# Four tiles of the first pass carry the maxima of the next phase, the turn of group 0 moves into tile 7, and the index loads move back

## The chip, the cores and the metric

One core of a Trainium2 chip runs the whole program. The metric is the device time of one execution in microseconds; lower is better. The engines are TensorE (PE, with its weight loads PEld), VectorE (DVE), ScalarE (ACT), GpSimd (POOL) and SyncE (SP). SP issues most of the transfers from its own queue (SPq), ScalarE a few from its own (ACTq).

## The reference

The input x has 4 sequences of 1024 tokens and 256 columns. After a layer norm, attention with 16 heads of 16 columns and a feed-forward block whose weights come out of a table of 16 values are both added to x.

```
xn = layernorm(x)
q, k, v = xn @ Wq, xn @ Wk, xn @ Wv            # 16 heads of 16 columns
scores = where(causal, q k^T, -inf) / sqrt(16)
ctx = softmax(scores) v
attn = ctx @ Wo + bo
gate, up = xn @ lut[gate_idx]^T, xn @ lut[up_idx]^T     # 688 columns
ffn = (silu(gate) * up) @ lut[down_idx]^T
out = x + attn + ffn
```

Products run in a 32-bit format of reduced precision; the kernel splits each operand into a high and a low half and adds three products.

## The kernel before, in words

The program has three phases. The first pass goes over 8 tiles of 512 tokens (NT = 8, two tiles for each sequence; tile n uses buffers u = n % 2). The second phase goes over 16 groups of 4 heads of one sequence (scores, exponentials, products with v). The third works out the feed-forward block and the output.

In a tile of the first pass TensorE (`project`, from L536) makes four blocks of q and k (w = 0 to 3, six products of 512 columns each), turns the next tile's normalised x with the identity matrix, and makes v in four parts. ScalarE (`split_tile`, L804) first waits until the stores of the tile two before, which used the same buffers, have landed (L805), then issues the load of x for two tiles ahead (L813), copies the high half of each block (`part_hi`), the turned x (`high`, then `keep_turned` for the copy to be stored, which waits at L839 for the same buffer's last store) and last v. VectorE normalises the next tile, takes the low halves (`part_lo`, L938) and the statistics. SP stores what the tile made (`store_tile`, L389): the turned x (xt, 512 KB), four times 512 KB of parts, and v (512 KB). Each store waits for the engine that makes it, in order.

A softmax needs the maximum of each row of scores. So for each group there are 20 "beats" of maxima (NMP = 20): in a beat TensorE makes score blocks (L616, with a causal mask, L602) and VectorE takes their maxima (`pair_max`, L986). Then the maxima are negated (`combine`), turned by TensorE (`turn_max`, L695), split into two rows by VectorE (`split_max`) and placed by four small transfers as two additional rows of the stack qst (`place_max`, L413). The scores proper (L627) then come out with the maximum already taken off, and ScalarE takes the exponential (L867). Beats need the group's stacks qst and kst, which SP loads from the stored parts by 12 transfers (`load_group`, L400).

In before the beats of group 0 lie in the last three tiles, seven to a tile (MIXED = 3, `project_mixed` on TensorE, `split_mixed` on VectorE); tiles 0 to 4 are plain. A mixed tile keeps q and k blocks in the banks that hold the turned x and v, so its first product waits for `keep_turned` of its own x (L572). Behind tile 7 come the first six beats of group 1 (HEAD = 6) alone, with the turn of group 0 behind the second of them. Then group 0 begins; its first score waits for its placed maxima (L662). In a group the order of beats, scores and values is a fixed list (`group_steps`); the six last beats in it are those of the group after next.

The stacks of group 0 are loaded by SP ahead of tile 3's stores (n == TPB + 1, L427), with a wait until the stores of tiles 0 and 1 have landed; those of group 1 ahead of tile 5's (n == NT - MIXED). The table's indices are loaded by SP at the start, by ten transfers (L382 to L386). GpSimd turns them into weights (L1143, 48 lookups) from the end of the last normalisation on, until wf_hi (L1150), for which SP waits near the end of the second phase (L470). Before its first exponential ScalarE waits until all stores of the first pass have landed (L851 to L854), since the exponentials overwrite those buffers.

Of the kernel before, what the change touches and what calls it, by code (L numbers as in the profile page):

```python
# [21 lines left out]
F32 = mybir.dt.float32  # L22
# [3 lines left out]
ALU = mybir.AluOpType  # L26
# [3 lines left out]
P = 128  # L30
# [146 lines left out]
def build(nc, x, wq, wk, wv, wo, bo, lut, gate_idx_t, up_idx_t, down_idx_t, out):  # L177
    with ExitStack() as ctx:
# [176 lines left out]


        @block.sync
        def _(sp):
# [17 lines left out]
            sp.wait_ge(idx_cleared, 1)  # L376
            gu_idx = idx[:, 0:GU_COLS].rearrange("p (c t n) -> p c t n", c=KC, n=P)
            for side, t in ((0, gate_idx_t), (1, up_idx_t)):
                for c in range(KC):
                    rows = t[c * P:(c + 1) * P]  # L380
                    whole = rows[:, 0:MT * P].rearrange("p (m n) -> p m n", n=P)
                    sp.dma_start(gu_idx[:, c, side:2 * MT:2, :], whole).then_inc(idx_landed, 16)  # L382
                    sp.dma_start(gu_idx[:, c, 2 * MT, 64 * side:64 * side + MR], rows[:, MT * P:]).then_inc(idx_landed, 16)
            dn_idx = idx[:, GU_COLS:].rearrange("p (m n) -> p m n", n=D)
            sp.dma_start(dn_idx[:, 0:MT], down_idx_t[0:MT * P].rearrange("(m p) n -> p m n", p=P)).then_inc(idx_landed, 16)
            sp.dma_start(dn_idx[0:MR, MT], down_idx_t[MT * P:]).then_inc(idx_landed, 16)  # L386


            def store_tile(t, u, n):  # L389
                sp.wait_ge(xt_out, n + 1)  # L390
                sp.dma_start(xt_d[n], xt[u][:]).then_inc(xt_stored[u], 16)
                for w in range(4):
                    sp.wait_ge(part_lo_done, after(part_lo_done, 4 * n + w + 1))
                    rows = qk_d[w // 2, :, bass.ds(t * D + (w % 2) * P, P), u * TOK:(u + 1) * TOK]
                    sp.dma_start(rows.rearrange("k p s -> p k s"), parts[u][:, w].bitcast(F32)).then_inc(qk_stored[u], 16)
                sp.wait_ge(v_out, after(v_out, n + 1))
                rows = v_d[bass.ds(t * GPB, GPB), u].rearrange("g p n -> p g n")
                sp.dma_start(rows, v_sb[u][:].rearrange("p g k d h -> p g (k d h)")).then_inc(v_stored[u], 16)

            def load_group(r, g):  # L400
# [12 lines left out]
            def place_max(r, g):  # L413
                sp.wait_ge(mx_split, g + 1)
                for p in range(PAIR):
                    for k in range(MROWS):
                        at = p * HALF + KROWS + k
                        dst = qst[r][at:at + 1].bitcast(F32).rearrange("o h (i q) -> o (h i) q", q=P)
                        src = mx_turned[p * PAIR * QB:(p + 1) * PAIR * QB, k].bitcast(F32)
                        sp.dma_start(dst, src).then_inc(max_landed[r], 16)  # L420

# [93 lines left out]
        def _(pe):  # L515
# [42 lines left out]
            def project_mixed(n, u, more):  # L558
# [3 lines left out]
                def first_beat():  # L562
                    i = next(beats)
                    if i is not None:
                        if i == 0:

                            pe.wait_ge(part_lo_done, after(part_lo_done, 4 * n))
                        beat((0, 0, 0, i), None)

# [3 lines left out]
                for w in range(4):  # L573
# [224 lines left out]
        def _(act):  # L798
# [108 lines left out]
        def _(dve):  # L907
# [32 lines left out]
            def split_tile(t, u, n):  # L940
# [8 lines left out]
                aggregate(u)  # L949

            def split_mixed(t, u, n, more, more2):

                beats = iter(mixed_beats(n))

                def first_max():
                    i = next(beats)
                    if i is not None:
                        pair_max(0, 0, i)

# [8 lines left out]
                part_lo(n, u, 3)  # L968
                first_max()
                if more2:  # L970
                    statistics(t + 1, u)
# [35 lines left out]
            for n in range(NT - MIXED, NT):  # L1007
                split_mixed(n // TPB, n % TPB, n, n + 1 < NT, n + 2 < NT)
            combine(0, 0)


            def split_max(t, r, g, bank):

                turned_mx = bank[0:HG * QB, 0:P]
                dve.wait_ge(mx_turn, g + 1)
                before = max_landed[(r - 1) % RING3]
                dve.wait_ge(before, after(before, (t + 1 if r else t) * PAIR * MROWS * 16))
                nc.vector.tensor_copy(mx_turned[:, 0], turned_mx).then_inc(mx_hi_done, 1)
                dve.wait_ge(mx_hi_done, g + 1)
                nc.vector.tensor_tensor(mx_turned[:, 1], turned_mx, mx_turned[:, 0], ALU.subtract).then_inc(mx_split, 1)  # L1020

            def maxima(t, r, g, bank=None):

                for i in range(NMP):
                    if i == 1 and not (isinstance(g, int) and g == 0):
                        split_max(t if r else t - 1, (r - 1) % RING3, g - 1, bank or score_bank(r - 2, TURN_UNIT))
                    pair_max(r, g, i)
                combine(r, g)

            maxima(0, 1, 1, ps_s[0])  # L1030
            phase2_groups(maxima, 2, NG)
# [173 lines left out]
```

## Time and profile before

| what | value |
|---|---|
| median of three runs | 794.22 us (793.99 to 801.0) |
| the profiled execution | 795.94 us, span 794.2 us |
| TensorE busy | 724.3 us (91%) |
| VectorE, ScalarE, GpSimd busy | 535.6, 439.6, 489.1 us |
| mean granted clock of TensorE | 0.985 |
| transfers | 93.42 MB, 118 GB/s in the mean |

The times in the rows below are microseconds from the span's start. A row of the timeline gives start, duration, engine, line, operation, output and input, how many instructions were merged, and in brackets the idle time ahead of it with what ended it. A window's row gives the length, each engine's busy time, TensorE's granted clock (1.00 is 2.4 GHz, 0.50 is 1.2), the busy share of the 16 transfer engines and what they moved.

### The profile page before, as it was taken

What the parts mean: (1) busy time and instruction counts of PE and PEld (TensorE: products, weight loads), DVE (VectorE), ACT (ScalarE), POOL (GpSimd) and SP (SyncE); (2) the same over time, 40 slices, a digit from 0 to 9 for tenths busy, and PEclk for the clock granted to TensorE, in tenths of its full rate; (3) what the DMA queues carried; (4) which work ended last, traced back from release to release, by engine and by line L of the source; (5) the groups of instructions that cost most, each with busy time, mean ns of one, the idle gap of its engine ahead of it and who ended that gap; (6) DMA issues with size and microseconds to landing.
All of it is one profiled execution on the core that took longest, in us unless ns stands there. A gap on an engine that the chain in (4) does not pass through costs nothing.

```text
span 794.2 us, 16148 instructions
## 1 busy us (share of the span) xinstructions
PE 724.3 (91%) x6240; PEld 477.7 (60%) x6240; DVE 535.6 (67%) x654; ACT 439.6 (55%) x798; POOL 489.1 (62%) x188
## 2 busy tenths in 40 slices
PE   3998989898898899899889899898999999999998
PEld 2886655444444444444444444443478988998897
DVE  4677886787777777778778777778026564456443
ACT  2664425667667667666667766767932333224312
POOL 2530799999999999999999998000026433143300
PEclk9999985999999999999999999999999999999999
DMA  7999985426516515625724733600064224422300
GB/s 228 322 336 373 357 255 67 67 58 120 83 50 113 107 41 98 108 48 90 122 44 81 121 53 72 120 30 29 35 188 128 94 78 135 129 67 80 126 26 26
DMA packets 69712, 93.42 MB, mean 118 GB/s; under 512 B 24288, under 2 KB 47120, under 8 KB 69648
## 3 DMA queue, kind: packets, MB, share of 16 engines
q1 hardware_dynamic: 66480, 89.41, 45.2%
q10 hardware_dynamic: 3168, 3.15, 1.4%
q8 instruction: 42, 0.69, 0.4%
q14 instruction: 22, 0.18, 0.1%
HBM read 53.90 MB, written 38.01 MB: 116 GB/s over the span
## 4 chain that ended last, share of the span: by engine, by line
PE 76%; ACT 8%; DVE 7%; DMA 5%; issue 2%; SPq 1%; POOL 0%; DVEq 0%; ACTq 0%; POOLq 0%
PE ps L522 30%; PE ps L709 18%; PE ps L616 16%; ACT ering L867 7%; PE ps L627 6%; PE ps L602 5%; DVE mx L986 5%; DMA qk_parts<-parts 2%; DMA xin<-in_L_attn_x 1%; DMA w_raw<-in_L_attn_Wo 1%; SPq L406 1%; PE ps L695 0%; DVE parts L938 0%; PE ps L533 0%; DVE xn L928 0%
## 5 line engine op out<-in xcount | busy, mean ns | idle before, releaser
L986 DVE TENSOR_REDUCE mx<-ps 128x2 f32<-128x1024 f32 (+2 forms) x320 | 350.6, 1116 | 99.3 <-PE ps L602 54.4
L867 ACT ACTIVATE ering<-ps 128x512 f32<-128x512 f32 x576 | 307.0, 614 | 143.9 <-PE ps L602 110.8
L616 PE MATMUL ps<-kst,qst 48*128 48x512 f32 (+3 forms) x768 | 234.8, 409 | 47.2 <-ACT ering L867 29.6
L1143 POOL TENSOR_SCALAR lut_tmp<-idx,lut_b 128x1408 f32<-128x1408 int32 (+1 forms) x45 | 232.5, 5167 | 4.6
L616 PEld LDWEIGHTS ps<-kst,qst 48*128 48x128 f32 x768 | 113.3, 189 | 185.9 <-DVE mx L986 68.6
L627 PE MATMUL ps<-qst,kst 50*128 50x512 f32 (+3 forms) x768 | 222.5, 394 | 0.8 <-ACT ering L867 0.8
L709 PE MATMUL ps<-ering,vg 128*32 128x512 f32 (+3 forms) x1536 | 163.5, 514 | 1.0 <-ACT ctx_sb L873 0.5
L1145 POOL TENSOR_TENSOR wf<-wf,lut_tmp 128x1408 f32<-128x1408 f32 (+1 forms) x45 | 147.7, 3283 | 3.8
L627 PEld LDWEIGHTS ps<-qst,kst 50*128 50x128 f32 x768 | 113.1, 190 | 9.5 <-ACT ering L867 7.4
L885 ACT ACTIVATE gated<-ps 128x512 f32<-128x512 f32 (+1 forms) x48 | 28.6, 596 | 116.7 <-PE ps L522 116.7
L1041 DVE TENSOR_TENSOR hid<-ps,gated 128x512 f32<-128x512 f32 x40 | 27.7, 692 | 81.1 <-ACT gated L885 80.9
L522 PE MATMUL ps<-xth,wf_lo 128*128 128x512 f32 x176 | 69.9, 397 | 0.0
L522 PE MATMUL ps<-xtl,wf_hi 128*128 128x512 f32 x176 | 69.8, 396 | 0.0
L522 PE MATMUL ps<-xth,wf_hi 128*128 128x512 f32 x176 | 68.7, 390 | 1.1 <-ACT ctx_sb L873 1.1
L1167 POOL TENSOR_TENSOR cx<-cx,per_sum 128x1024 f32<-128x1024 f32 x8 | 19.5, 2441 | 74.3 <-DMA per_sum<-one_over_sums 74.2
L709 PEld LDWEIGHTS ps<-ering,vg 128*32 128x32 f32 x1536 | 44.8, 145 | 31.5 <-issue 16.5
L602 PE MATMUL ps<-mask_qk,ident_b 64*128 64x128 bf16 (+2 forms) x768 | 59.5, 226 | 0.0
L1154 POOL CAST xth<-xt 128x1024 fp32r<-128x1024 f32 x8 | 9.3, 1164 | 73.6 <-DMA xt<-xn_turned 73.6
L522 PE MATMUL ps<-wf_lo,hid_hi 128*128 128x256 f32 x192 | 54.2, 282 | 0.0
L522 PE MATMUL ps<-wf_hi,hid_hi 128*128 128x256 f32 x192 | 54.0, 281 | 0.0
L522 PE MATMUL ps<-wf_hi,hid_lo 128*128 128x256 f32 x192 | 53.8, 280 | 0.0
L1048 DVE TENSOR_TENSOR hid_lo<-hid,hid_hi 128x512 fp32r<-128x512 f32 (+1 forms) x48 | 46.9, 978 | 7.9 <-ACT hid_hi L898 7.3
(84 smaller groups left out, 946.9 us busy)
## 6 DMA issues: line engine op xcount, KB each, us to landing
qk_parts<-parts SPq DMA_DIRECT2D x32, 512.0 KB, 7.9
qst<-qk_parts SPq DMA_DIRECT2D x96, 128.0 KB, 4.3
kst<-qk_parts SPq DMA_DIRECT2D x96, 128.0 KB, 6.7
context<-ctx_sb SPq DMA_DIRECT2D x16, 512.0 KB, 6.4
xn_turned<-xt SPq DMA_DIRECT2D x8, 512.0 KB, 8.3
v_rows<-v_sb SPq DMA_DIRECT2D x8, 512.0 KB, 6.9
vg<-v_rows SPq DMA_DIRECT2D x32, 128.0 KB, 6.0
xt<-xn_turned SPq DMA_DIRECT2D x8, 512.0 KB, 3.4
```

The lines of the kernel that those rows point to most:

```text
L522: mm = nc.tensor.matmul(dst, left, right, start=start and i == 0, stop=stop and i == n - 1)
L602: return nc.tensor.matmul(dst[:, :, c0:c1], ident_b[rows, slot], moving, start=False, stop=bool(half), skip_group_check=True)
L616: return nc.tensor.matmul(ps_m[i % MBANKS][:, p, o * w:(o + 1) * w], qst[r][rows, heads[o] // PAIR, qb * P:(qb + 1) * P], kst[r][rows, hea ...
L627: return nc.tensor.matmul(unit_bank(r, g, u)[:, col:col + w], kst[r][rows, h // PAIR, j * P:(j + 1) * P], qst[r][rows, h // PAIR, q0:q0 + ...
L709: mm = nc.tensor.matmul(ps_cx[32 * h:32 * h + 2 * DH, q0 % 512:q0 % 512 + w], vg[r][:, j, :, h], e, start=v in (0, HALVES[0] + 1), stop=v ...
L867: nc.scalar.activation(ering[:, u % ERING], unit_bank(r, g, u), ACT.Exp, scale=SCALE).then_inc(exp_done, 1)
L885: nc.scalar.activation(gated[m % 2][0:rows], ps_gu[m % 2][0:rows, 0], ACT.Silu).then_inc(gated_done, 1)
L986: nc.vector.tensor_reduce(dst, ps_m[i % MBANKS][:, :, 0:n * w].rearrange("p e (h k) -> p e h k", k=w), AX.X, ALU.max).then_inc(reduced, 1)
L1041: nc.vector.tensor_tensor(hid[m % 2][:], ps_gu[m % 2][:, 1], gated[m % 2][:], ALU.mult).then_inc(hid_done, 1)
L1048: nc.vector.tensor_tensor(hid_lo[0:rows, m], hid[m % 2][0:rows], hid_hi[0:rows, m], ALU.subtract).then_inc(hid_lo_done, 1)
L1143: then(nc.gpsimd.tensor_scalar(dst, idx[:, c0:c1], float(v), lut_b[:, v:v + 1], ALU.is_equal, ALU.mult))
L1145: then(nc.gpsimd.tensor_tensor(wf[:, c0:c1], wf[:, c0:c1], picked, ALU.add))
```

## The change

- MIXED goes from 3 to 4: tiles 4 to 7 are mixed. Their beats are the 20 of group 0 and then the six of group 1 (HEAD): tile 4 has 0 to 6, tile 5 has 7 to 13, tile 6 has 14 to 19 and the first of group 1, tile 7 the other five. No beats stand alone behind tile 7.
- `combine` for group 0 follows its last beat, in tile 6. The turn of group 0 stands in tile 7, behind the q and k products; `split_max` follows the fourth low half there.
- The four transfers of group 0's maxima are issued by ScalarE behind tile 7's copies of v, not by SP behind all stores.
- SP loads the stacks of group 0 ahead of tile 2's stores, and those of group 1 ahead of tile 4's. The ten index loads stand ahead of tile 7's stores.

```diff
-MIXED = 3
+MIXED = 4
-assert MIXED * TILE_BEATS >= NMP and NT - MIXED >= TPB
+assert MIXED * TILE_BEATS >= NMP + HEAD and NT - MIXED >= TPB
 def mixed_beats(n):
     at = (n - NT + MIXED) * TILE_BEATS
-    return [i if 0 <= i < NMP else None for i in range(at, at + TILE_BEATS)]
+    beats = [(0, i) for i in range(NMP)] + [(1, i) for i in range(HEAD)]
+    return [beats[i] if i < len(beats) else None for i in range(at, at + TILE_BEATS)]
...
+        def move_max(eng, r, g):
+            eng.wait_ge(mx_split, g + 1)
+            for p in range(PAIR):
+                for k in range(MROWS):
...
+                    eng.dma_start(dst, src).then_inc(max_landed[r], 16)
...
             for n in range(NT):
-                if n == TPB + 1:
+                if n == TPB:
                     for u in range(TPB):
                         sp.wait_ge(qk_stored[u], after(qk_stored[u], 4 * 16))
                         sp.wait_ge(v_stored[u], after(v_stored[u], 16))
...
                     load_group(0, 0)
+                if n == NT - 1:
+                    load_indices()
                 if n == NT - MIXED:
...
             load_values(1, 1)
-            place_max(0, 0)
...
                     project_qk(n, u, w)
                     first_beat()
+                if not more:
+                    pe.wait_ge(part_lo_done, after(part_lo_done, 4 * n + 1))
+                    turn_max(0, ps_s[0])
...
-            for i in range(HEAD):
-                beat((0, 1, 1, i), None)
-                if i == 1:
-                    pe.wait_ge(v_out, after(v_out, NT))
-                    pe.wait_ge(part_lo_done, after(part_lo_done, 4 * NT))
-                    turn_max(0, ps_s[0])
+            pe.wait_ge(v_out, after(v_out, NT))
+            pe.wait_ge(part_lo_done, after(part_lo_done, 4 * NT))
...
             for n in range(NT):
                 split_tile(n // TPB, n % TPB, n, n + 1 < NT, n + 2 < NT)
+            move_max(act, 0, 0)
```

On SP the program's order from tile 1's stores to tile 3's was this (xn_turned is xt's place in memory, qst and kst are stacks, the parts carry buffer 90 for even tiles and 91 for odd ones):

```order
28 L391 DMA xn_turned<-xt_89 128x1024
29 L395 DMA qk_parts<-parts_91 128x2x512 x4
30 L398 DMA v_rows<-v_sb_93 128x4x256
31 L391 DMA xn_turned<-xt_88 128x1024
32 L395 DMA qk_parts<-parts_90 128x2x512 x4
33 L398 DMA v_rows<-v_sb_92 128x4x256
34 L406 DMA qst_66<-qk_parts 16x2x1024 x6
35 L406 DMA kst_63<-qk_parts 16x2x1024 x6
36 L391 DMA xn_turned<-xt_89 128x1024
```

and on SP it is now, from the same stores of tile 1 on:

```order
18 L397 DMA xn_turned<-xt_89 128x1024
19 L401 DMA qk_parts<-parts_91 128x2x512 x4
20 L404 DMA v_rows<-v_sb_93 128x4x256
21 L426 DMA qst_66<-qk_parts 16x2x1024 x6
22 L426 DMA kst_63<-qk_parts 16x2x1024 x6
23 L397 DMA xn_turned<-xt_88 128x1024
24 L401 DMA qk_parts<-parts_90 128x2x512 x4
25 L404 DMA v_rows<-v_sb_92 128x4x256
```

The twelve loads moved ahead of the six stores of tile 2, and with them the wait for the landing of tile 1's stores.

Further down on SP, from the stores of tile 6 (buffers 88, 90, 92) to those of tile 7, the ten index loads now stand between:

```order
40 L404 DMA v_rows<-v_sb_92 128x4x256
41 L414 DMA idx<-in_L_ffn_gate_idx 128x5x128
...
50 L418 DMA idx<-in_L_ffn_down_idx 48x256
51 L397 DMA xn_turned<-xt_89 128x1024
52 L401 DMA qk_parts<-parts_91 128x2x512 x4
53 L404 DMA v_rows<-v_sb_93 128x4x256
54 L430 DMA vg_70<-v_rows 128x4x64 x2
55 L426 DMA qst_68<-qk_parts 16x2x1024 x6
```

Before, they stood at the head of the queue, and the four transfers of the maxima (qst_66<-mx_turned) stood behind the two loads of vg_70; these four are on ScalarE's queue now.

On TensorE the end of tile 7 (the last products of v) and the beats of group 1 (kst_64) up to group 0's first scores (qst_66 on the left) were:

```order
433 L522 MATMUL ps<-w_hi,xtl_87 128x256
434 L616 MATMUL ps<-kst_63,qst_66 128x512 x2
...
440 L616 MATMUL ps<-kst_64,qst_67 128x256 x4
441 L602 MATMUL ps<-mask_qk,ident_b 128x2x128 x2
442 L602 MATMUL ps<-mask_qk,ident_b 128x2x64 x2
443 L695 MATMUL ps<-ident,neg_mx 32x128
444 L616 MATMUL ps<-kst_64,qst_67 128x384 x2
...
456 L616 MATMUL ps<-kst_64,qst_67 128x512
457 L627 MATMUL ps<-qst_66,kst_63 128x512
```

and TensorE's order there is now, from the turn on:

```order
428 L714 MATMUL ps<-ident,neg_mx 32x128
429 L537 MATMUL ps<-w_hi,xth_85 128x256
...
441 L635 MATMUL ps<-kst_64,qst_67 128x512 x2
442 L621 MATMUL ps<-mask_qk,ident_b 128x128 x2
443 L621 MATMUL ps<-mask_qk,ident_b 128x64 x2
...
455 L537 MATMUL ps<-w_hi,xtl_87 128x256
456 L635 MATMUL ps<-kst_64,qst_67 128x512
457 L646 MATMUL ps<-qst_66,kst_63 128x512
```

The turn moved ahead of the products of v, the sixth beat lies between them, and group 0's first scores (with a beat of group 1 that goes with them in both) follow the last product of v directly.

## Rows read from the trace of the kernel before

**Rows 1.** Windows of 10 us (columns as told above, in that order).
```profile
30.00:40.00 10.00, 10.00 (x61) 8.70 (x59) 7.38 (x21) 6.35 (x11) 5.34 (x5) 1.00 1.06 378
...
120.00:130.00 10.00, 9.34 (x62) 5.83 (x64) 5.95 (x6) 4.84 (x10) 9.74 (x3) 0.50 0.92 119
```

**Rows 2.** Windows of tiles 5, 6 and 7 and of the beats behind them.
```profile
66.00:80.96 14.96, 14.44 (x99) 10.19 (x99) 12.06 (x25) 6.28 (x11) 1.21 (x2) 1.00 1.06 385
80.96:96.08 15.12, 14.14 (x85) 9.77 (x83) 14.41 (x24) 6.27 (x11) 11.07 (x4) 1.00 1.06 349
96.08:108.40 12.32, 12.32 (x76) 8.68 (x76) 9.21 (x10) 4.31 (x9) 11.95 (x5) 1.00 1.02 391
108.40:116.15 7.75, 4.88 (x49) 2.65 (x47) 7.17 (x10) 1.70 (x4) 7.67 (x2) 0.72 0.47 130
```

**Rows 3.** Timeline of SP's queue in the first pass.
```profile
10.05 0.59 SPq L382 DMA_DIRECT2D idx<-in_L_ffn_gate_idx  x1
...
48.19 3.88 SPq L406 DMA_DIRECT2D qst<-qk_parts  x6
...
55.86 0.42 SPq L391 DMA_DIRECT2D xn_turned<-xt  x1
...
97.79 0.36 SPq L398 DMA_DIRECT2D v_rows<-v_sb  x1
...
112.17 2.61 SPq L420 DMA_DIRECT2D qst<-mx_turned  x4
```

**Rows 4.** The store of tile 1's v, by its tile: issue and landing.
```profile
L398 SPq DMA_DIRECT2D v_rows<-v_sb x1: 360/360/360, 38.3 to 38.3; - x1
...
DMA to landing us min/median/max: 6.8/6.8/6.8
```

**Rows 5.** The twelve stack loads of group 2, by their tiles: issues, landing of kst's.
```profile
L406 SPq DMA_DIRECT2D qst<-qk_parts x6: 371/423/424, 115.0 to 117.3; - x6
...
L406 SPq DMA_DIRECT2D kst<-qk_parts x6: 423/423/424, 117.8 to 120.1; - x6
...
DMA to landing us min/median/max: 6.1/7.6/8.9
```

**Rows 6.** The last of the ten index loads, by its tile, and the landing times.
```profile
L386 SPq DMA_DIRECT2D idx<-in_L_ffn_down_idx x1: 605/605/605, 14.9 to 14.9; - x1
...
DMA to landing us min/median/max: 3.0/3.6/6.1
```

**Rows 7.** The store of tile 7's v (and a load behind it), by tile.
```profile
L398 SPq DMA_DIRECT2D v_rows<-v_sb x1: 359/359/359, 110.1 to 110.1; - x1
...
DMA to landing us min/median/max: 3.5/3.7/3.8
```

**Rows 8.** The chain of waits: start, us, what. The last parts of tile 3.
```profile
58.41 11.64 DMA qk_parts<-parts
```

**Rows 9.** Timeline of ScalarE: tile 5's turned x, tile 7's v, first exponentials.
```profile
64.85 1.01 ACT L841 COPY xt<-ps 128x1024 f32<-128x1024 f32 x1 [2.72 <-DMA xn_turned<-xt]
...
108.12 1.98 ACT L827 COPY v_sb<-ps 128x256 f32<-128x256 f32 x4 [3.60 <-PE ps L522]
...
117.75 1.09 ACT L867 ACTIVATE ering<-ps 128x512 f32<-128x512 f32 x2 [7.65 <-PE ps L602]
```

**Rows 10.** Timeline of TensorE: first scores of groups 0, 1 and 2.
```profile
116.15 1.19 PE L627 MATMUL ps<-qst,kst 50*128 50x512 f32 x2
...
150.42 0.72 PE L627 MATMUL ps<-qst,kst 50*128 50x512 f32 x2
...
179.48 0.72 PE L627 MATMUL ps<-qst,kst 50*128 50x512 f32 x2
```

**Rows 11.** Timelines of GpSimd and SP: first lookup, wf_hi, and what follows it.
```profile
86.12 5.04 POOL L1143 TENSOR_SCALAR wf<-idx,lut_b 128x1408 f32<-128x1408 int32 x1 [1.60 <-DVE xn L928]
...
490.48 3.81 POOL L1150 CAST wf_hi<-wf 128x4352 fp32r<-128x4352 f32 x1
...
523.61 0.58 SPq L471 DMA_DIRECT2D xt<-xn_turned  x1
```

More of the change, by code:

```diff
@@ L157, in context_out_before @@
     return at[-1], at[0]
-MIXED = 3
+MIXED = 4
 TILE_BEATS = 7
-assert MIXED * TILE_BEATS >= NMP and NT - MIXED >= TPB
+assert MIXED * TILE_BEATS >= NMP + HEAD and NT - MIXED >= TPB
 def mixed_beats(n):
     at = (n - NT + MIXED) * TILE_BEATS
-    return [i if 0 <= i < NMP else None for i in range(at, at + TILE_BEATS)]
+    beats = [(0, i) for i in range(NMP)] + [(1, i) for i in range(HEAD)]
+    return [beats[i] if i < len(beats) else None for i in range(at, at + TILE_BEATS)]
+TURN_PLACE = 3
+assert mixed_beats(NT - 1)[0:2] == [(1, 0), (1, 1)] or mixed_beats(NT - 2)[-1] == (1, 0)
 STEPS = group_steps()
@@ L354, in phase2_groups @@
                 body(g // RING3, g % RING3, g)
+        def move_max(eng, r, g):
+            eng.wait_ge(mx_split, g + 1)
+            for p in range(PAIR):
+                for k in range(MROWS):
+                    at = p * HALF + KROWS + k
+                    dst = qst[r][at:at + 1].bitcast(F32).rearrange("o h (i q) -> o (h i) q", q=P)
+                    src = mx_turned[p * PAIR * QB:(p + 1) * PAIR * QB, k].bitcast(F32)
+                    eng.dma_start(dst, src).then_inc(max_landed[r], 16)
         @block.sync
@@ L375, in _ @@
                 sp.dma_start(t[HALF:P, 1], t[0:HALF, 0]).then_inc(halves_swapped, 16)
[L376 to L386, printed above, removed]
             def store_tile(t, u, n):
@@ L398, in store_tile, with load_indices @@
                 sp.dma_start(rows, v_sb[u][:].rearrange("p g k d h -> p g (k d h)")).then_inc(v_stored[u], 16)
+            def load_indices():
+                sp.wait_ge(idx_cleared, 1)
+                gu_idx = idx[:, 0:GU_COLS].rearrange("p (c t n) -> p c t n", c=KC, n=P)
+                for side, t in ((0, gate_idx_t), (1, up_idx_t)):
+                    for c in range(KC):
+                        rows = t[c * P:(c + 1) * P]
+                        whole = rows[:, 0:MT * P].rearrange("p (m n) -> p m n", n=P)
+                        sp.dma_start(gu_idx[:, c, side:2 * MT:2, :], whole).then_inc(idx_landed, 16)
+                        sp.dma_start(gu_idx[:, c, 2 * MT, 64 * side:64 * side + MR], rows[:, MT * P:]).then_inc(idx_landed, 16)
+                dn_idx = idx[:, GU_COLS:].rearrange("p (m n) -> p m n", n=D)
+                sp.dma_start(dn_idx[:, 0:MT], down_idx_t[0:MT * P].rearrange("(m p) n -> p m n", p=P)).then_inc(idx_landed, 16)
+                sp.dma_start(dn_idx[0:MR, MT], down_idx_t[MT * P:]).then_inc(idx_landed, 16)
             def load_group(r, g):
@@ L413, in place_max @@
             def place_max(r, g):
[L414 to L420, printed above, removed]
+                move_max(sp, r, g)
             def store_context(g):
@@ L562, in first_beat @@
                 def first_beat():
-                    i = next(beats)
-                    if i is not None:
-                        if i == 0:
+                    which = next(beats)
+                    if which is not None:
+                        g, i = which
+                        if (g, i) == (0, 0):
                             pe.wait_ge(part_lo_done, after(part_lo_done, 4 * n))
-                        beat((0, 0, 0, i), None)
+                        beat((0, g, g, i), None)
                 pe.wait_ge(xtl_done, n + 1)
@@ L949, in split_tile, with split_max @@
                 aggregate(u)
+            def split_max(t, r, g, bank):
+                turned_mx = bank[0:HG * QB, 0:P]
+                dve.wait_ge(mx_turn, g + 1)
+                before = max_landed[(r - 1) % RING3]
+                dve.wait_ge(before, after(before, (t + 1 if r else t) * PAIR * MROWS * 16))
+                nc.vector.tensor_copy(mx_turned[:, 0], turned_mx).then_inc(mx_hi_done, 1)
+                dve.wait_ge(mx_hi_done, g + 1)
+                nc.vector.tensor_tensor(mx_turned[:, 1], turned_mx, mx_turned[:, 0], ALU.subtract).then_inc(mx_split, 1)
             def split_mixed(t, u, n, more, more2):
@@ L955, in first_max @@
                 def first_max():
-                    i = next(beats)
-                    if i is not None:
-                        pair_max(0, 0, i)
+                    which = next(beats)
+                    if which is not None:
+                        g, i = which
+                        pair_max(g, g, i)
+                        if (g, i) == (0, NMP - 1):
+                            combine(0, 0)
                 if more:
@@ L969, in split_mixed @@
                 first_max()
+                if not more:
+                    split_max(0, 0, 0, ps_s[0])
                 if more2:
@@ L1008, in _, with maxima @@
                 split_mixed(n // TPB, n % TPB, n, n + 1 < NT, n + 2 < NT)
[L1009 to L1026, printed above, removed]
+            def maxima(t, r, g, begun=0):
+                for i in range(begun, NMP):
+                    if i == 1:
+                        split_max(t if r else t - 1, (r - 1) % RING3, g - 1, score_bank(r - 2, TURN_UNIT))
                     pair_max(r, g, i)
                 combine(r, g)
-            maxima(0, 1, 1, ps_s[0])
+            maxima(0, 1, 1, HEAD)
             phase2_groups(maxima, 2, NG)
```

## The prediction

> **What bounds the kernel now.** The change touches only the first pass (eight tiles of projections, 0 to 110 us) and the start of group 0, so I read that stretch alone, in this order: engine use in windows, the SP queue in order of time, the landings of single transfers, the chain of waits, and last the rows of ScalarE and TensorE where they wait. The reader should see three things.
>
> First, from 30 us on the transfers are saturated: 378 GB/s at a DMA share above 1 [rows 1], 349 to 391 in the tiles that follow [rows 2], and a 512 KB store that lands 3.7 us after its issue in a quiet queue (110.1) takes 6.8 us at 38.3 [rows 4, 7]. Stores are not free here, because tile n+2 reuses the buffers of tile n: ScalarE may write tile 5's parts only when tile 3's have landed, and may keep tile 5's turned x only when tile 3's is stored. Before tile 5 both waits show: the turned copy starts at 64.85, 2.72 us late, behind the store of xt, and the last store of the parts lands at 58.41 + 11.64 = 70.05, which is on the chain [rows 8, 9]. They are late for one reason: SP issued twelve stack loads of group 0 from 48.19 on, ahead of tile 3's stores (first one at 55.86) [rows 3].
>
> Second, a tile with maxima between its products lasts 14.96 and 15.12 us (tiles 5 and 6) and TensorE is busy 14.4 and 14.1 of it; tile 7, which turns no next tile, is busy throughout [rows 2]. So the mixed tiles are near what TensorE can do.
>
> Third, after tile 7 come six beats of group 1 alone. There TensorE is busy 4.88 of 7.75 us, and the granted clock falls to 0.72 in the mean [rows 2], then to 0.50 for 120 to 130 us [rows 1], that is 1.2 GHz of 2.4. Group 0's first score comes at 116.15, its first exponential at 117.75 [rows 9, 10]. From first score to first score group 0 takes 150.42 - 116.15 = 34.27 us, group 1 takes 179.48 - 150.42 = 29.06 [rows 10]: the low clock costs group 0 about 5.2 us.
>
> Everything after the first exponential is the same program in both kernels, so the question is when that exponential starts and at which clock.
>
> **The change, part by part.** All times are from the span's start.
>
> *Group 0's loads one tile earlier.* SP now waits, ahead of tile 2's stores, until tile 1's have landed: the last, of v, is issued at 38.3 and takes 6.8, so SP stands until 45.1 [rows 4]. Queued behind that wait are the twelve loads and then tile 2's six stores, which before were issued from 38.7 on without a wait. When does tile 2's xt land? Before, the same sequence took 64.85 - 48.19 = 16.66 us from first load to landed xt [rows 3, 9], with a full queue ahead of it; the full queue is worth 6.8 - 3.7 = 3.1 us [rows 4, 7], which leaves 13.6 as the lower bound, 58.7. In a quiet queue twelve such loads take from 115.0 to 120.1 + 8.9 = 129.0, which is 14.0 [rows 5], so 59.1 before xt can follow. Upper bound: all of 16.66, at 61.75. I take 59.5, by the quiet loads, since the queue will have drained. The parts land 70.05 - 64.85 = 5.2 later, at 64.7. So tile 4 gets both waits that tile 5 has now, and tile 5 starts 66.00 - 64.85 = 1.15 us after its xt lands: tile 4 will start near 60.65.
>
> *Tile 4 gets maxima.* From there tile 4 is what tile 5 was (beats 0 to 6, the same two waits, x for two tiles ahead again issued late), moved by 60.65 - 66.00 = -5.35. Tile 5 then is what tile 6 was, so tile 6 starts at 96.08 - 5.35 = 90.7. One mixed tile more at 15.0 (mean of the two) puts tile 7's start at 105.8. Tile 7 holds five beats between its products as before (the sixth lay behind them), and the turn, a single transpose that I cost at nothing: were it to wait for DVE, five beats' work still covers it. From tile 7's start to the store of its v is 110.1 - 96.08 = 14.0, of which ScalarE's copies are 1.98 [rows 2, 7, 9]. So TensorE ends the products at 117.8, v is copied and its store issued at 119.8.
>
> *The six beats of group 1.* Their 7.75 us stretch [rows 2] goes; that is the gain, already in the sum, since group 0 now may follow directly. What takes its place is a wait for group 0's maxima.
>
> *Maxima placed by ScalarE.* DVE splits them inside tile 7, but ScalarE issues the four transfers behind its wait for tile 7's v products, at 117.8. Before, SP issued them at 112.17 and the first score followed at 116.15, 3.98 later [rows 3, 10]. So the first score comes at 121.8 and its exponential 1.6 us later [rows 9, 10], at 123.4. Queued behind the four on ScalarE are only the exponentials. Group 0's first beat waits for these rows ahead of every matmul in it, so TensorE stands idle from 117.8 to 121.8, with nothing else to do.
>
> *Indices late.* Removing ten loads (128 x 4352 words, 2.2 MB) from the start gains nothing: they have landed by 21.0 [rows 6], before the saturated stretch, and the first engine that waits for a transfer behind them is ScalarE ahead of tile 5 [rows 9]. Put before tile 7's stores, they are in front of what the exponentials wait for: ScalarE waits for all stores of tile 7, as the exponentials overwrite those buffers. SP gets there when tile 6's v is stored, 97.79 + 0.36 - 96.08 = 2.07 after tile 7's start [rows 2, 3], at 107.9. Before, they took from 10.05 to 14.9 + 6.1 = 21.0, that is 10.9 [rows 3, 6], with about 1 MB of other transfers among them. If they take all of that, the queue is free at 118.8, and tile 7's 3.1 MB at 391 GB/s (the rate of tile 7's window [rows 2]) take 8.0: landed at 126.8. If they hide wholly, v lands 119.8 + 3.7 = 123.5. The truth lies between; nearer the lower, because the index loads shared the engines when they were measured. I take 124.2. GpSimd starts its 48 lookups when the indices are there, at up to 118.8 against 86.12 before, 32.7 later. Its wf_hi then ends at 494.3 + 32.7 = 527.0, and SP asks for it at 523.61 plus the shift of about 6.4: hidden, by 3 us [rows 11]. SP's own needs behind that wait come later still.
>
> **The sum.** First exponential at 124.2 instead of 117.75: +6.4 us, and group 0 at the low clock as before, 0. Against the profiled execution's 795.94 (span 794.2) that makes 802.3. That execution lies 1.72 above the median of the three runs, 794.22, so on the median: **800.6 us**.
>
> The clock is where a rule and this trace can be weighed. The trace shows the clock falling in the one stretch of the pass where TensorE was idle for 2.87 of 7.75 us, while it stood at 1.00 through the tiles before, idle for at most 0.98 of 15.12 [rows 2]. The Trainium skill (TensorE: Matmul & The Clock Gate, "Why this matters for your kernels") says to leave no idle gaps of some microseconds between bursts of matmuls, or the clock goes back to half. It speaks against this change, since 4 us of idle now stand ahead of group 0. By it the sum stays as it is; if the clock held, 5.2 us would come off.
>
> **The rivals.**
>
> *A. The clock holds (or comes back early).* For it: the beats now lie among dense products, and the thin stretch that preceded the fall is gone. Against it: the idle time of 4 us ahead of group 0 is longer than all that the beats leave now. Price: 800.6 - 5.2 = 795.4. It decides once the idle stretch ahead of group 0 is well under the 2.87 us of now.
>
> *B. The stores land late.* Loads at their upper bound (+2.25, tile 2's xt at 61.75) and the indices in full in front of tile 7's stores (126.8, +2.6): 805.5. For it: the parts' store already takes 11.64 us under such a backlog [rows 8], and the small transfers of the maxima could wait as well. Against: the queue is nearly drained at both places. It is slower by over 1% from +8 us on.
>
> *C. Faster.* The loads do not hold tile 2's xt: issued over 55.86 - 48.19 = 7.7 us [rows 3], xt lands 3.7 later, at 56.5, 3.0 earlier than I say; the first exponential follows the maxima at 120.4, and the clock holds. 794.22 + (120.4 - 117.75) - 5.2 = 791.7. Against it: the twelve loads alone take 14 us, not 7.7, however they are issued [rows 5].
>
> A rule that could soften B: DMA: Bandwidth & Descriptors ("Queues, rings and completion order") of the Trainium skill says that each transfer engine takes turns between the queues of different issuers, so the maxima on ScalarE's queue need not stand behind SP's stores. By that rule the 3.98 holds; no row here shows small transfers of ScalarE.
>
> **How the numbers follow.** My forecast (+2 to +8) 0.55, A 0.12, B 0.25, C 0.08, of which 0.04 goes beyond 1%. The range reaches from between C and A to B's time: 793 to 806. A measurement of this kernel can tell about 1%, so that is the bound of the classes: faster by over 1% (under 786.3) 0.04, slower (over 802.2) 0.25, within 0.71.
>
> **What would show it.** Tile 4's first product near 60.6 behind ScalarE's late copy of xt; the stack loads on SP from 45; tile 7's start near 106; TensorE idle some 4 us ahead of group 0's first score; the first exponential released by tile 7's stores, near 124; a granted clock of 0.5 through most of group 0; the phases behind unchanged in length. It is wrong if tile 4 starts near 55 without a wait, if the clock stays at 1, or if SP's wait for wf_hi shows up near 525.

## The result and the profile after

The changed kernel takes 806.32 us (median of 4 runs, 805.89 to 806.9), the kernel before 794.87 (median of 4): a ratio of 1.0142 with an interval of 1.0112 to 1.0172. It is slower by 1.4%, by 11.45 us. The forecast was 800.6 with a range of 793 to 806 and "within 1%" as the likeliest class; the measured time lies 0.3 us above the range and in the class slower.

| what | before | after |
|---|---|---|
| profiled execution (span) | 795.94 (794.2) | 805.89 (804.1) |
| TensorE busy | 724.3 (91%) | 724.6 (90%) |
| mean granted clock | 0.985 | 0.981 |
| TensorE's first score of group 0 | 116.15 | 126.81 |
| first exponential | 117.75 | 128.42 |

TensorE does the same work, so the ten microseconds between the two profiled executions are idle time or low clock. The first score of group 0 is 10.66 later and the two spans differ by 9.9: all of the loss is there before group 0 begins. TensorE's waits in that stretch are two (line of TensorE, what it waited for: us in total, times, longest):

```profile
PE ps L635 <- DMA qst<-mx_turned: 9.1, 1, 9.1
PE ps L537 <- ACT xt L857: 7.3, 1, 7.3
```

Windows of the same stretch: the wait ahead of tile 4, tiles 4 to 7, the wait ahead of group 0, and group 0 up to group 1's first score (length, busy times of PE, PEld, DVE, ACT, POOL, granted clock, DMA share, GB/s):

```profile
54.55:61.83 7.28, 0.01 (x2) 0.03 (x1) 2.36 (x9) 1.16 (x2) 1.21 (x2) 0.73 1.01 272
61.83:77.42 15.59, 15.59 (x99) 11.10 (x99) 10.19 (x15) 6.42 (x11) 0.00 (x0) 0.91 1.06 382
77.42:91.37 13.95, 13.95 (x83) 9.76 (x83) 13.59 (x25) 6.27 (x11) 1.21 (x2) 1.00 1.06 347
91.37:105.44 14.07, 14.07 (x94) 9.99 (x93) 13.65 (x22) 6.51 (x12) 1.21 (x2) 1.00 1.04 402
105.44:117.70 12.26, 12.24 (x83) 8.74 (x81) 9.05 (x12) 3.82 (x8) 0.00 (x0) 1.00 0.85 255
117.70:126.81 9.11, 0.00 (x0) 0.03 (x1) 0.00 (x0) 1.97 (x4) 8.18 (x2) 0.78 0.97 345
126.81:161.12 34.31, 32.02 (x257) 16.63 (x257) 22.52 (x23) 19.51 (x37) 33.57 (x9) 0.71 0.36 56
```

Against [rows 2]: the mixed tiles are now full (13.95 of 13.95, 14.07 of 14.07), and the thin stretch of beats (4.88 of 7.75) is gone. In its place stand two stretches in which TensorE does nothing. Group 0 takes 34.31, as before (34.27, [rows 10]).

The chain of waits in order of time (start, us, what) shows what each idle stretch hangs on:

```profile
38.04 6.56 DMA v_rows<-v_sb
50.31 10.34 DMA xn_turned<-xt
60.67 1.02 ACT xt L857
...
117.72 0.61 ACT v_sb L843
...
121.00 5.56 DMA qst<-mx_turned
126.81 0.76 PE ps L635
128.42 0.61 ACT ering L885
```

The first stretch is tile 1's v store, then the twelve loads, then tile 2's store of the turned x, which lands 10.34 after its issue. The second is the last of the four transfers of the maxima: 5.56 from issue to landing. ScalarE's timeline has their four issues:

```profile
60.67 1.01 ACT L857 COPY xt<-ps 128x1024 f32<-128x1024 f32 x1 [8.32 <-DMA xn_turned<-xt]
...
117.73 0.60 ACTq L372 DMA_DIRECT2D qst<-mx_turned  x1
...
118.37 1.26 ACTq L372 DMA_DIRECT2D qst<-mx_turned  x1
...
119.66 2.64 ACTq L372 DMA_DIRECT2D qst<-mx_turned  x2
128.42 1.08 ACT L885 ACTIVATE ering<-ps 128x512 f32<-128x512 f32 x2 [8.73 <-PE ps L621]
```

Before, the four were issued in 2.61 and the first score came 1.37 after the last issue's end [rows 3, 10]. Now issuing takes 117.73 to 122.30, that is 4.57, and the score comes 4.51 later: 9.08 for what was 3.98. Both halves grew, the issues and the landings. The landings of the four by their tile, in the kernel before and now:

```profile
DMA to landing us min/median/max: 1.9/2.0/2.4
```

```profile
DMA to landing us min/median/max: 5.6/5.7/6.1
```

SP's timeline shows what the transfer engines were busy with: the ten index loads and behind them all of tile 7's stores.

```profile
44.81 2.66 SPq L426 DMA_DIRECT2D qst<-qk_parts  x6
...
107.34 0.51 SPq L414 DMA_DIRECT2D idx<-in_L_ffn_gate_idx  x1
...
112.69 0.52 SPq L418 DMA_DIRECT2D idx<-in_L_ffn_down_idx  x1
113.25 0.42 SPq L397 DMA_DIRECT2D xn_turned<-xt  x1
113.72 4.25 SPq L401 DMA_DIRECT2D qk_parts<-parts  x4
119.71 0.36 SPq L404 DMA_DIRECT2D v_rows<-v_sb  x1
```

By tile, the landing of that last store of v, 3.5 to 3.8 in [rows 7], is now (us min/median/max):

```profile
DMA to landing us min/median/max: 6.8/6.8/6.8
```

GpSimd's timeline shows the indices themselves: it waits for them until 118.53 and still ends wf_hi at 523.22 + 3.82 = 527.04, while SP asks for it at 534.18.

```profile
118.53 5.04 POOL L1163 TENSOR_SCALAR wf<-idx,lut_b 128x1408 f32<-128x1408 int32 x1 [24.57 <-DMA idx<-in_L_ffn_down_idx]
...
523.22 3.82 POOL L1170 CAST wf_hi<-wf 128x4352 fp32r<-128x4352 f32 x1
```

### The profile page after: what moved, and what is told of

It reads as the page before. It is cut to its first block, busy times and chain, and to the rows that moved or that the text cites. A ratio compares the mean times of both kernels' runs of the same rounds, so it can differ in the third digit from the quotient of the medians.

```text
span 804.1 us, 16148 instructions
## 1 busy us (share of the span) xinstructions
PE 724.6 (90%) x6240; PEld 478.0 (59%) x6240; DVE 535.5 (67%) x654; ACT 440.3 (55%) x798; POOL 490.6 (61%) x188
## 4 chain that ended last, share of the span: by engine, by line
PE 80%; ACT 8%; DVE 5%; DMA 3%; issue 2%; SPq 1%; ACTq 0%; DVEq 0%
PE ps L537 34%; PE ps L728 18%; PE ps L635 17%; ACT ering L885 7%; PE ps L621 6%; PE ps L646 5%; DVE mx L1019 5%; DMA xn_turned<-xt 1%; DMA v_rows<-v_sb 1%; DMA qst<-mx_turned 1%; DMA w_raw<-in_L_attn_Wo 1%; SPq L426 1%; PE ps L548 1%; PE ps L714 0%; ACT v_sb L843 0%
## 5 line engine op out<-in xcount | busy, mean ns | idle before, releaser
L885 ACT ACTIVATE ering<-ps 128x512 f32<-128x512 f32 x576 | 307.0, 612 | 144.7 <-PE ps L621 111.9
L621 PE MATMUL ps<-mask_kq,ident_b 64*128 64x128 bf16 (+2 forms) x640 | 52.0, 234 | 0.0
```

The lines of the kernel that those rows point to most:

```text
L621: return nc.tensor.matmul(dst[:, :, c0:c1], ident_b[rows, slot], moving, start=False, stop=bool(half), skip_group_check=True)
L885: nc.scalar.activation(ering[:, u % ERING], unit_bank(r, g, u), ACT.Exp, scale=SCALE).then_inc(exp_done, 1)
```

## The experiments

Each ratio is to the kernel before in the same round, which took 796.62 us beside the first four experiments, 794.3 beside the next four and 794.8 beside the last two. So times of different rounds are compared by their ratios.

**Theory.** Two causes, both transfers. The stack loads, one tile earlier, hold tile 2's stores and so tile 4 (7.3 us). The four small transfers of the maxima share the transfer engines with the index loads and tile 7's stores, all issued just ahead of them (9.1 us instead of 4). The low clock in group 0 is unchanged. **Rivals:** ScalarE as the issuer is what makes the maxima slow; the idle stretch ahead of group 0 makes the clock fall, and so costs twice.

### The index loads back at the start

```diff
+            load_indices()
             for n in range(NT):
...
-                if n == NT - 1:
-                    load_indices()
```

> The changed kernel with the ten index loads back at the head of SP's queue, nothing else. Theory 'backlog' (the four transfers of group 0's maxima take 8.8 us from first issue to landing because the index loads push 3 MB of tile 7's stores into the same moment): they take some 4 us again, the first score comes near 121.8 instead of 126.8, the time falls by about 5 us to 801. Rival 'issuer' (ScalarE's queue is slow for them whatever else moves): first score stays at 126 to 127, the time falls by less than 1 us. Tile 4 starts at 61.8 under both.

Measured: 805.42 us, ratio 1.0114 (1.0082 to 1.0146). The four transfers of the maxima, by their tile, then windows of the wait ahead of group 0, and of group 0:

```profile
L372 ACTq DMA_DIRECT2D qst<-mx_turned x4: 599/607/611, 117.6 to 119.5; - x4
...
DMA to landing us min/median/max: 1.9/1.9/3.5
```

```profile
117.55:123.22 5.67, 0.00 (x0) 0.03 (x1) 0.00 (x0) 1.95 (x4) 5.59 (x2) 0.77 0.53 139
123.22:155.43 32.21, 29.95 (x259) 16.04 (x259) 22.50 (x23) 19.45 (x37) 31.55 (x8) 0.78 0.40 60
```

The wait falls from 9.1 to 5.67 and the transfer engines are half empty in it (share 0.53 for 0.97). So 3.4 of the 5.1 us by which the wait was longer than forecast were the indices. The issuer and the place are the same as in the changed kernel, yet the issues take 0.60 us each again and most of the four land in 1.9, as in the kernel before: ScalarE's queue is not slow by itself. The other 1.7 are left; the longest landing, 3.5 for 2.4 at most, falls beside the store of v. That this store is the cause was not tried. Group 0 is 2.1 shorter, at a mean clock of 0.78 for 0.71. In the time, where 5 us were expected, little of this is seen: the interval overlaps that of the changed kernel, and this run's profiled execution has two later groups that lasted 31 us instead of 29 (last section).

### The stack loads back ahead of tile 3's stores

```diff
-                if n == TPB:
+                if n == TPB + 1:
                     for u in range(TPB):
```

> The changed kernel with group 0's twelve stack loads back ahead of tile 3's stores (as in the kernel before), maxima still in four tiles. Theory 'loads': tile 4's first product comes at 54.6 without the 7.3 us wait, but its first beat then waits for the stacks until about 62 to 63, against 64.7 in the changed kernel; so the first score moves up by 1 to 2 us only, time 804 to 805. Rival 'order' (the wait for tile 2's stores is what costs, not the loads as such): tile 4's gain is kept whole, 5 to 7 us, time 799 to 801.

Measured: 806.81 us, ratio 1.0125 (1.0106 to 1.0143). TensorE's waits:

```profile
PE ps L635 <- DMA qst<-mx_turned: 9.0, 1, 9.0
PE ps L635 <- issue: 6.9, 1, 6.9
```

Tile 4 no longer waits for its turned x, but its first beat waits 6.9 (55.22 to 62.08). The profile names no releaser there ("issue"); what the program waits for at that beat is the stacks. The first score comes at 126.06, only 0.75 earlier, and the time lies above the expected 804 to 805. The idle time only moves: with seven beats in tile 4, the twelve loads are late in either place.

### The maxima placed by SyncE

```diff
                 store_tile(n // TPB, n % TPB, n)
+            place_max(0, 0)
             load_values(1, 1)
...
-            move_max(act, 0, 0)
```

> The changed kernel with the four transfers of group 0's maxima on SP's queue, behind tile 7's last store and ahead of the loads of v, instead of on ScalarE's. Theory 'backlog, first in first out': they are issued from 120.1 and stand behind all of tile 7's stores, landing near 128, first score 1 to 2 us later than 126.8, time 807 to 808. Rival 'issuer': SP issues them at 0.59 us each and they land within 4 us, first score near 124.5, time 804.

Measured: 807.13 us, ratio 1.0132 (1.0115 to 1.0149). SP issues the four from 121.07 on, behind the store of v, and TensorE's wait is

```profile
PE ps L636 <- DMA qst<-mx_turned: 9.3, 1, 9.3
```

The first score comes at 127.91, 1.1 later than with ScalarE. But this execution was already 0.95 behind when ScalarE copied tile 7's v (117.72 in the changed kernel):

```profile
118.67 1.96 ACT L844 COPY v_sb<-ps 128x256 f32<-128x256 f32 x4 [3.72 <-PE ps L538]
```

Counted from there, TensorE waits 9.3 instead of 9.1. So the rival falls, as in the first experiment: the issuer is not what makes them slow, and a queue of their own, with an issue that starts at the end of the products and not 2.4 us behind it, saves only 0.2 us.

### The late indices alone, in the kernel before

```diff
             for n in range(NT):
+                if n == NT - 1:
+                    load_indices()
```

The ten loads at the head of SP's queue go; nothing else changes.

> The kernel before with one part of the change: the ten index loads ahead of tile 7's stores. Theory 'backlog': the maxima there are issued by SP behind tile 7's stores, which now come some 5 us later and behind 2.2 MB; the beats of group 1 cover until 116.15, so only what lands later than that shows: first score 117 to 120, time 796 to 799. Rival 'no cost where beats cover it': 795, as before.

Measured: 801.56 us, ratio 1.0065 (1.0041 to 1.0089). In the kernel before, with its beats as cover, the late indices alone delay group 0's first score from 116.15 to 120.47 (timeline of TensorE):

```profile
120.47 0.76 PE L618 MATMUL ps<-kst,qst 48*128 48x512 f32 x1 [6.87 <-issue]
```

This part of the change, priced in the prediction at under 1 us (124.2 for 123.4), costs 4.3 us at the first score by itself. The time, 4.9 above the kernel before in this round, lies above the expected 796 to 799, but not all of it is shown to be the indices': at group 1's turn 2.2 us are left (144.7 for 142.5), and this profiled execution has two later groups of 31 us instead of 29.

### Half of the stack loads issued by ScalarE

This run and all that follow have the indices at the start, as the first experiment.

```diff
+                        if g == 0 and which == 1:
+                            continue
...
+                if n == TPB + 1:
+                    act.wait_ge(qk_stored[0], after(qk_stored[0], 4 * 16))
...
+                            nc.scalar.dma_start(kst[0][at:at + DH].bitcast(F32), rows[p]).then_inc(stacks_landed[0], 16)
```

> e1 (indices first) with group 0's six loads of kst issued by ScalarE at the head of tile 3, while SP issues the six of qst. Theory 'one queue' (the twelve loads write 16 rows each and run one behind the other in SP's queue; on two queues they overlap): the loads are done near 53 instead of 58, tile 2's xt lands 5 us earlier, the idle 7.1 us ahead of tile 4 shrink to 1 to 3 and the first score comes 4 to 6 us earlier than e1's 123.2: time 799 to 801. Rival 'bandwidth' (the transfer engines are saturated by these loads however they are queued): idle stays at 6 to 7, time as e1, 805.

Measured: 803.68 us, ratio 1.0154 (1.0112 to 1.0196). The timelines of SP and ScalarE:

```profile
46.79 0.42 SPq L397 DMA_DIRECT2D xn_turned<-xt  x1
```

```profile
57.83 1.01 ACT L866 COPY xt<-ps 128x1024 f32<-128x1024 f32 x1 [6.28 <-DMA xn_turned<-xt]
```

Half of the loads no longer stand ahead of tile 2's store of xt in SP's queue. It is issued 2.8 us earlier than in the first experiment (49.55), and the copy that waits for it starts 1.6 earlier (59.44), 11.0 after the issue for 9.9: the store's issue moved, but its landing became slower. TensorE still waits 5.2 ahead of tile 4 and 1.6 at the first beat, together the 6 to 7 of the rival, and the first score comes at 124.97, 1.75 later than in the first experiment instead of 4 to 6 earlier.

### The turn at the head of tile 7

```diff
+                if not more:
+                    pe.wait_ge(v_out, after(v_out, n))
+                    turn_max(0, ps_qk[n][3])
...
+                    if n == NT - 1 and w == 0:
+                        move_max(sp, 0, 0)
...
-            move_max(act, 0, 0)
+            act.wait_ge(qk_stored[0], after(qk_stored[0], B * 4 * 16))
```

ScalarE's waits for tile 7's last stores and TensorE's wait for the copies of v also move to where those buffers are first overwritten.

> e1 with the turn of group 0 at the head of tile 7 (in the bank of its last block), the maxima split ahead of its low halves and placed by SP behind the first of its stores; TensorE waits for v's copies only at the third score, ScalarE only for the stores whose buffers the exponentials take. Theory 'late maxima': the 5.7 us of idle ahead of group 0 go, first score 117.5 to 118, first exponential near 119.7; the clock then holds, so group 0 takes 21 us from first score to turn instead of 24.3: time 796 to 798. If the clock falls all the same: 800. Rival 'the stores or v's copies decide': first exponential stays at 123 or later, time 803 to 805.

Measured: 797.82 us, ratio 1.0063 (1.0038 to 1.0089). TensorE's waits:

```profile
PE ps L538 <- ACT xt L861: 7.4, 1, 7.4
PE ps L719 <- ACT v_sb L847: 1.7, 1, 1.7
PE ps L638 <- DVE mx L1024: 1.3, 1, 1.3
```

Windows of tile 7 up to the first score, and of group 0:

```profile
106.35:121.81 15.46, 13.74 (x82) 9.65 (x82) 9.24 (x12) 3.81 (x8) 15.09 (x5) 0.89 0.56 206
121.81:153.91 32.10, 28.56 (x260) 15.37 (x259) 22.51 (x23) 21.24 (x41) 31.36 (x9) 0.84 0.50 85
```

No wait for the maxima is left; they land while TensorE still multiplies. The loss is 0.6% for 1.1%, inside the expected time, but not on the expected path. The first score comes at 121.81 and not at 117.5 to 118: the turn now waits 1.7 for tile 6's copies of v and a beat 1.3 for VectorE, and tile 7 lasts 15.46 up to the score, at a mean clock of 0.89. In group 0 the clock falls here too (0.84). Group 1's first score is only 1.5 us earlier than in the first experiment (153.91 for 155.43); the rest of the difference between the two spans lies behind it, where the first experiment's execution has its two longer groups. The loads' 7.4 us of idle time remain.

### Both of these together

> e5 and e6 together. If both theories hold, the gains add up: first score near 112.5, clock at 1 through group 0, time 790 to 793, under the 795 to 797 of the kernel before. If loads are a matter of bandwidth: as e6.

Measured: 800.82 us, ratio 1.0092 (1.0058 to 1.0126), no better than the turn alone: here TensorE waits for the turned x of tile 4 for 9.6 us, and the first score comes at 123.31. Splitting the loads between two queues is no cure.

### The wait ahead of group 0 filled with products

```diff
-            pe.wait_ge(v_out, after(v_out, NT))
             pe.wait_ge(part_lo_done, after(part_lo_done, 4 * NT))
+            for i in range(24):
+                nc.tensor.matmul(ps_s[1], w_hi[:, 0, 0, 0:P], xth[1][:, 0], start=True, stop=True, skip_group_check=True)
+            pe.wait_ge(v_out, after(v_out, NT))
```

> e1 with 24 products of 512 columns that nothing reads (5.6 us) in the idle stretch of TensorE ahead of group 0. Added work, so the output is the same. Theory 'clock' (group 0 is long because the clock falls in that stretch): the granted clock stays at 1, group 0 takes 21.2 us from first score to turn instead of e1's 24.3, time 802. Rival 'start' (group 0 is long because its exponentials start late against the scores, not because of the clock): 24 us stay, time 805.

Measured: 802.68 us, ratio 1.0116 (1.0085 to 1.0146), that of the first experiment (1.0114). Windows of the fill, of group 0's start, of the low clock, and of all of group 0:

```profile
118.43:124.13 5.70, 5.70 (x26) 4.31 (x25) 0.00 (x0) 2.03 (x4) 5.54 (x2) 1.00 0.48 131
124.13:128.44 4.31, 3.28 (x36) 2.04 (x35) 3.06 (x3) 2.69 (x6) 4.21 (x2) 1.00 0.90 158
128.44:142.09 13.65, 13.06 (x87) 6.72 (x87) 7.67 (x8) 7.00 (x14) 13.38 (x4) 0.50 0.72 92
124.13:156.86 32.73, 29.89 (x260) 15.30 (x259) 22.61 (x23) 19.58 (x37) 32.07 (x8) 0.79 0.43 62
```

TensorE is busy without a break up to group 0, at full clock, and the clock falls all the same, 4.3 us into group 0. So the idle stretch is not the only thing that brings it down, and filling it gains nothing: 32.73 for 32.21 in the first experiment. Since the clock fell, this run does not show how long group 0 would be at full clock.

### A version that keeps the gain: beats only where the stacks have landed

The turn inside tile 7 as above but behind its first block, the stack loads where the kernel before has them, and the beats dealt out unevenly: 3, 8, 9 and 6 in tiles 4 to 7, none in the first four places of tile 4.

```diff
+SLOT_BEATS = [[0, 0, 0, 0, 1, 1, 1], [1, 1, 1, 1, 1, 2, 1], [1, 1, 1, 2, 1, 2, 1], [1, 1, 1, 1, 1, 1, 0]]
...
-                if n == TPB:
+                if n == TPB + 1:
...
                 for w in range(4):
+                    if w == 1 and not more:
+                        pe.wait_ge(v_out, after(v_out, n))
+                        turn_max(0, ps_qk[n][3])
```

> The sixth run (turn inside tile 7 behind its first product, maxima placed by SyncE, indices at the start) with the stack loads of group 0 back ahead of tile 3's stores, where the kernel before has them, and tile 4's first four places left empty: beats 3, 8, 9 and 6 in tiles 4 to 7. Theory: what is left of the loss is the loads (7.4 us of idle TensorE ahead of tile 4, and the low clock around it), and it only exists because the first beat needs the stacks by 55; with the first beat put after the stacks' landing near 62, the idle stretch goes. Tile 4 then starts near 54.6 and ends near 67, tiles 5 and 6 take 15 to 16, the first score comes at 110 to 114 (before: 116.15), the first exponential at 112 to 116, the clock holds through tiles 4 to 7, and turn 1 comes at 136 to 139 (before: 142.5): 788 to 791 us, a ratio of 0.993 to 0.996 to the kernel before. Rival: SyncE's tile 3 stores, now behind the loads again, hold tile 5 (its turned copy and its parts) and tiles with 8 and 9 beats make the maxima on VectorE the bound: first score no earlier than 118 and 795 to 798 us.

Measured: 791.64 us (12 runs) against 794.8, ratio 0.9959 (0.9939 to 0.998): faster than the kernel before by 0.4%. TensorE's longest waits up to 130 us, then windows of most of tile 6, of tile 7 and of group 0:

```profile
PE ps L642 <- DVE mx L1026: 3.4, 4, 1.2
PE ps L642 <- DVE parts L965: 1.5, 1, 1.5
```

```profile
84.00:100.00 16.00, 14.54 (x84) 9.73 (x83) 13.63 (x19) 5.18 (x9) 13.88 (x5) 0.89 1.05 403
...
100.00:114.05 14.05, 14.05 (x105) 10.18 (x103) 10.68 (x15) 4.68 (x9) 13.76 (x4) 1.00 0.67 247
114.05:146.94 32.89, 30.00 (x265) 15.56 (x260) 23.73 (x24) 21.05 (x41) 32.15 (x9) 0.79 0.48 83
```

The idle 7.4 us are gone (the longest wait is 1.5), group 0's first score comes 2.1 before that of the kernel before and group 0 is 1.4 shorter: 3.5 at group 1's first score (146.94 for 150.42), which is the difference of the two spans (790.7 for 794.2). The clock did not hold as expected: it is 0.89 in the mean from 84 to 100 us, where TensorE is busy 14.54 of 16.00, and 0.79 in group 0. In one of the twelve executions the mean clock of the whole program was 1.000; it took 788.8 us.

The same with beats 4, 8, 8 and 6:

> As the run above, with three places of tile 4 left empty instead of four: beats 4, 8, 8 and 6 in tiles 4 to 7. Theory: the first beat now stands ahead of tile 5's turn of x, near 60, and waits up to 2 us for the stacks that land near 62; the tiles behind have one beat fewer to catch up: within 2 us of the run above, 789 to 793. Rival (VectorE bounds the tiles with 8 and 9 beats): this one is faster than the run above by 1 us or more.

Measured: 792.72 us, ratio 0.9964 (0.9942 to 0.9985). The first beat waits 3.4 for the stacks, where up to 2 were expected, and the time is within 1.1 us of the run above, as expected. So the time gives no sign that VectorE bounds the fuller tiles, though TensorE does wait for its maxima there: 3.4 in all in the run above, 2.0 in this one.

## Why the prediction was right and wrong

- **Loads one tile earlier: right** (forecast first, measured in brackets). SP was to start them at 45.1 (44.81); the turned x of tile 2 was to land at 59.5 (copy at 60.67, inside the bounds of 58.7 and 61.75); tile 4 was to start at 60.65 (61.83). That the loads do not hold xt (rival C) is out.
- **Tiles 4 to 7: right in sum, by luck** (measured first, forecast in brackets). Tile 4 starts 1.2 late and lasts 15.59 instead of 14.96, as its first products run at the low clock (0.91 in its window); the prediction had no such term. Tiles 5 and 6 last 13.95 and 14.07 instead of some 15.0 taken from [rows 2], since they wait for nothing. The two misses cancel: tile 7 starts at 105.44 (105.8), the products end at 117.7 (117.8), the store of v is issued at 119.71 (119.8).
- **The six beats' stretch goes: right**, and the turn inside tile 7 made no wait of its own in the changed kernel.
- **"Maxima placed by ScalarE": this step failed.** The 3.98 was taken from an issue into a queue with little ahead of it and carried into a stretch at 345 to 402 GB/s. It measured 9.08, so the first score came at 126.81 instead of 121.8. The issues took 4.57 for 2.61, and each landing 5.6 to 6.1 for 1.9 to 2.4. The first experiment puts 3.4 of the 5.1 down to the index loads; what holds the other 1.7 stays open. The step set the end: the first exponential follows the first score by 1.6, as forecast. Rival B named it ("the small transfers of the maxima could wait as well") without a price.
- **"Indices late": mis-sized, and the second to fail.** I took 124.2 for the landing of v, near the lower bound of 123.5, "because the index loads shared the engines when they were measured". The indices took their full time, from 107.34 until GpSimd got them at 118.53, and v landed at 119.71 + 6.8 = 126.5, near the upper bound of 126.8. Had the maxima gone as forecast, this alone would by the prediction's own reckoning have put the first exponential at about 126.5 instead of 124.2; no run shows that case.
- **The sum.** The first exponential is 10.7 late instead of 6.4; the span is 9.9 longer instead of 6.4. The direction, the places and the causes were as written; the two terms at tile 7's end made the difference between 0.8% and 1.4%.
- **Group 0 at the low clock as before: right** (34.31 for 34.27). In the changed kernel the clock also fell around the wait ahead of tile 4 (0.73 in its window). The rule of the Trainium skill on idle gaps (TensorE: Matmul & The Clock Gate, "Why this matters for your kernels") agrees with that. Keeping to it was not enough here: in the kernel before the clock fell among the six beats, where TensorE's longest single wait was 1.3 us, and in the filled run it fell with no wait ahead of group 0. Rival A asked for little idle time ahead of group 0: the filled run had that, and the clock did not hold. A's price of 5.2 stays an estimate, as no profiled execution held the clock through group 0.
- **wf_hi hidden: right.** It ended at 527.04 (527.0), and SP asked for it 7 us later.
- **The rule that was to soften B: did not hold the 3.98.** The first of the four, issued at 117.73, landed 5.6 later, at 123.3, ahead of the last parts of tile 7, which SP had issued at 116.82 and which landed 8.3 later, at 125.1. The Trainium skill (DMA: Bandwidth & Descriptors, "Queues, rings and completion order") says that the transfer engines take turns between queues, and the trace agrees so far. But the score came 4.51 after the end of the last issue instead of 1.37, so a queue of their own did not keep the four from being late. Issued by SyncE behind the store of v, they made TensorE wait 9.3 instead of 9.1: that is what the own queue was worth.

## What to carry to other kernels

A latency taken from a quiet stretch is not a price: before carrying it over, list what the change itself issues in the microseconds ahead, and for a small transfer that TensorE waits for with nothing else to do, take the landing time under load. Loads that are moved "where they are free" are free only until the next transfer that someone waits for; here 2.2 MB that hid at the start cost 4.3 us at the first score behind the pass. And where work is moved ahead to fill a gap, it needs its inputs there: the gain came only when the beats were put behind the landing of their stacks, and the maxima were turned early enough to land under products.

## What the hardware showed that was not expected

The twelve stack loads keep the transfer engines full at less than half of their usual rate. While they ran in the changed kernel (windows):

```profile
50.50:53.50 3.00, 3.00 (x23) 2.77 (x22) 2.09 (x4) 1.85 (x3) 0.00 (x0) 1.00 1.04 148
```

A share of 1.04 at 148 GB/s, against 382 to 402 for stores at a share of 1.04 to 1.06. Each of them fills 16 partitions; whether that is the cause was not tried.

The clock falls without an idle stretch ahead (the filled run), and it falls at times in the middle of the second phase, in some executions and not in others. In the first experiment's profiled execution a stretch there shows

```profile
195.00:210.00 15.00, 13.67 (x125) 6.20 (x125) 10.76 (x14) 8.97 (x19) 14.63 (x5) 0.89 0.26 61
```

with TensorE busy for 13.67 of 15, and the group lasts 31 us instead of 29. What brings it down there stays open. Of the twelve runs of the uneven version the shortest, 788.8 us, had a mean clock of 1.000 and the longest, 794.3 us, one of 0.986. So the clock goes with a part of the 1 to 6 us by which runs of one kernel differ, and a change worth 3 us is read from the trace sooner than from the times.
